# A batch's ranks from one product instead of two: the running counts ride in row 0 of the choices

## The diff under test

Row 0 of `both` no longer holds row 0's own choices but the running counts of all batches before (with an expert's first position, e x N, in them). `earlier` becomes the triangle of the rows behind, with its row 0 all ones, so one product gives every row its rank (counted from the back) plus the running counts. In row 0 of `m2d` stand then the counts of everything but row 0's own choices; DVE adds these (`own0`) and writes the next `base_row`. GpSimd adds the one-hot rows, makes `own0`, and copies `base_row` over row 0 of `both`; it no longer adds to `cum`. The two whole counts come from `first` (row 0 ones, the rest zeros) with `both`.

```diff
...
-        earlier = sb("earlier", [P, P])
+        earlier = sb("earlier", [P, P]); first = sb("first", [P, P])
...
         both = sb("both", [P, E])
-        cum = sb("cum", [P, E])
+        base_row = sb("base_row", [1, E]); own0 = sb("own0", [1, 2, E])
...
-        both_ready = sem("both_ready"); ranked = sem("ranked"); cum_ready = sem("cum_ready")
+        both_ready = sem("both_ready"); ranked = sem("ranked"); cum_ready = sem("cum_ready"); chosen = sem("chosen")
...
                 c = B
                 pool.iota(iota_i[:, c:c + 2], pattern=[[1, 2]], base=2 * N, channel_multiplier=2).then_inc(rcst, 1)
                 pool.iota(iota_i[:, c + 2:c + 2 + E], pattern=[[1, E]], base=0, channel_multiplier=0).then_inc(rcst, 1)
-                pool.iota(iota_i[:, c + 2 + E:c + 2 + 2 * E], pattern=[[N // P, E]], base=0,
+                pool.iota(iota_i[:, c + 2 + E:c + 2 + 2 * E], pattern=[[N, E]], base=0,
                           channel_multiplier=0).then_inc(rcst, 1)
                 c = B + 2 + 2 * E
                 pool.iota(iota_i[:, c:c + MAXT], pattern=[[TILE, MAXT]], base=0, channel_multiplier=0).then_inc(rcst, 1)
                 pool.iota(iota_i[:, c + MAXT:c + MAXT + TILES], pattern=[[1, TILES]], base=0,
                           channel_multiplier=0).then_inc(rcst, 1)
                 pool.wait_ge(rcst, 8)
                 pool.affine_select(out=earlier[:, :], in_=ones[:, :], compare_op=ALU.is_ge, fill=0.0,
-                                   base=-1, pattern=[[1, P]], channel_multiplier=-1).then_inc(rcst, 1)
+                                   base=-1, pattern=[[-1, P]], channel_multiplier=1).then_inc(rcst, 1)
                 pool.tensor_copy(xhat[:, :, D], iota_i[:, 0:B]).then_inc(rcst, 1)
                 pool.tensor_copy(fill[:, :, D], iota_i[:, B:B + 2]).then_inc(rcst, 1)
                 pool.memset(fill[:, :, D + 1], -1.0).then_inc(rcst, 1)
                 pool.tensor_copy(iota_e[:, :], iota_i[:, B + 2:B + 2 + E]).then_inc(rcst, 1)
-
-                pool.tensor_copy(cum[:, :], iota_i[:, B + 2 + E:B + 2 + 2 * E]).then_inc(rcst, 1)
+                pool.tensor_copy(base_row[:, :], iota_i[0:1, B + 2 + E:B + 2 + 2 * E]).then_inc(rcst, 1)
                 pool.tensor_copy(thr[:, :], iota_i[:, c:c + MAXT]).then_inc(rcst, 1)
                 pool.tensor_copy(tile_no[:, :], iota_i[:, c + MAXT:c + MAXT + TILES]).then_inc(rcst, 1)
-                pool.wait_ge(rcst, 16)
+                pool.memset(first[:, :], 0.0).then_inc(rcst, 1)
+                pool.wait_ge(rcst, 17)
+                pool.memset(first[0:1, :], 1.0).then_inc(rcst, 1)
+                pool.memset(earlier[0:1, :], 1.0).then_inc(rcst, 1)
+                pool.wait_ge(rcst, 19)
                 def rstd1_of(b):
                     pool.wait_ge(mean1, b + 1)
...
                 def choices(b):
                     pool.wait_ge(oh_ready, b + 1)
                     before(pool, ranked, b)
+                    pool.tensor_tensor(both[:, :], oh[:, b % 2, 0, :], oh[:, b % 2, 1, :], ALU.add).then_inc(chosen, 1)
+                    before(pool, cum_ready, b - 1)
+                    pool.tensor_tensor(own0[:, b % 2, :], oh[0:1, b % 2, 0, :], oh[0:1, b % 2, 1, :], ALU.add)
+                    pool.wait_ge(chosen, b + 1)
                     before(pool, cum_ready, b)
-                    pool.tensor_tensor(both[:, :], oh[:, b % 2, 0, :], oh[:, b % 2, 1, :], ALU.add).then_inc(both_ready, 1)
+                    pool.tensor_copy(both[0:1, :], base_row[:, :]).then_inc(both_ready, 1)
                 def tag(b):
                     pool.wait_ge(logits_read, b + 1)
                     pool.tensor_copy(xhat[:, b, D + 1:D + 2], idx[:, b % 2, 0:1]).then_inc(tagged, 1)
-                def count(b):
-                    pool.wait_ge(ranked, b + 1)
-                    pool.wait_ge(both_ready, b + 1)
-                    pool.tensor_tensor(cum[:, :], cum[:, :], both[:, :], ALU.add).then_inc(cum_ready, 1)
+                def total():
+                    pool.wait_ge(ranked, B)
+                    pool.wait_ge(cum_ready, B)
+                    pool.tensor_copy(both[0:1, :], base_row[:, :]).then_inc(both_ready, 1)
                 def place(b):
                     pool.wait_ge(row_ready, b + 1)
...
                     if ever(s): shift(s)
                     if ever(s - 3): rstd2_of(s - 3)
                     if ever(s - 7): scatter(s - 7)
-                    if ever(s - 6): count(s - 6)
+                    if s - 6 == B - 1: total()
                     if ever(s - 2): biased_sum(s - 2)
                     if ever(s - 3): router_rows(s - 3)
                     if ever(s - 5): choices(s - 5)
...
                     pe.wait_ge(logits_read, b + 1)
                     pe.wait_ge(both_ready, b + 1)
                     if b == 0:
-                        pe.wait_ge(rcst, 16)
-                    before(pe, cum_ready, b)
+                        pe.wait_ge(rcst, 19)
                     if b == EARLY:
-                        pe.matmul(m2e, ones[:, :], cum[:, :], start=True, stop=True)
-                    pe.matmul(m2d, earlier[:, :], both[:, :], start=True, stop=False)
-                    pe.matmul(m2d, ones[:, :], cum[:, :], start=False, stop=True).then_inc(ranked, 1)
+                        pe.matmul(m2e, first[:, :], both[:, :], start=True, stop=True)
+                    pe.matmul(m2d, earlier[:, :], both[:, :], start=True, stop=True).then_inc(ranked, 1)
                 def second_sum(s):
                     b = s - 3
...
                     mm.then_inc(mixed, 1)
                 def all_counts():
-                    pe.wait_ge(cum_ready, B)
+                    pe.wait_ge(both_ready, B + 1)
                     pe.wait_ge(rank_read, B)
-                    pe.matmul(m2e, ones[:, :], cum[:, :], start=True, stop=True).then_inc(rt_cnt, 1)
+                    pe.matmul(m2e, first[:, :], both[:, :], start=True, stop=True).then_inc(rt_cnt, 1)
                 def p_up(i, c, par):
                     if c == 0:
...
                     dve.wait_ge(logits_read, b + 1)
                     before(dve, both_ready, b - 1)
                     if b == 0:
-                        dve.wait_ge(rcst, 16)
+                        dve.wait_ge(rcst, 19)
                     dve.tensor_tensor(oh[:, b % 2, :, :], iota_e[:, :].unsqueeze(1).to_broadcast([P, 2, E]),
                                       idx[:, b % 2, 0:2].unsqueeze(2).to_broadcast([P, 2, E]),
                                       ALU.is_equal).then_inc(oh_ready, 1)
...
                     upto(dve, x_out, b + 3)
                     dve.wait_ge(oh_ready, b + 1)
                     before(dve, row_ready, b - 1)
+                    dve.tensor_tensor(base_row[:, :], m2d[0:1, :], own0[:, b % 2, :], ALU.add).then_inc(cum_ready, 1)
                     dve.tensor_tensor(rnk[:, b % 2, :, :], oh[:, b % 2, :, :],
                                       m2d.unsqueeze(1).to_broadcast([P, 2, E]), ALU.mult).then_inc(rank_read, 1)
```

## The computation

```python
x = layernorm(x + attention(x, ...))          # 16 heads, scores times a decay
x = layernorm(x + cross_attention(x, ctx, ...))
# ffn
xf = _layernorm(x.reshape(-1, Dd), ln_g, ln_b)
logits = xf @ router_w
scores, idx = jax.lax.top_k(logits, K)        # K = 2 of E = 8
gate = jax.nn.softmax(scores, axis=-1)
gates_e = jnp.zeros((N, E), xf.dtype).at[jnp.arange(N)[:, None], idx].add(gate)
def body(acc, p):
    gcol, g, b, w1, bb1, w2, bb2, wo, bbo = p
    return (acc + gcol[:, None] * _expert(xf, g, b, w1, bb1, w2, bb2, wo, bbo), None)
out, _ = jax.lax.scan(body, jnp.zeros_like(xf), (gates_e.T, eg, eb, W1, b1, W2, b2, Wo, bo))
x = layernorm(x + out)
```

## Baseline

| | us |
|---|---|
| median of 3 runs | 659.1 (658.13 to 659.37) |
| the profiled execution's own time | 660.0 |
| its span in the profile | 658.3 |
| PE busy | 571.1 (87%) |
| DVE busy | 517.6 (79%) |
| ACT busy | 413.3 (63%) |
| POOL busy | 396.9 (60%) |

### Its profile

One profiled execution on the slowest core, in us unless ns is written; L12 is line 12 of the kernel. 1 busy time (PEld: TensorE's weight loads), 2 busy tenths in 40 slices (PEclk: granted clock), 3 DMA queues, 4 the chain that ended last, 5 costly groups with the idle time before them and its releaser, 6 DMA issues. The chain is left out here.

```text
span 658.3 us, 18037 instructions
## 1 busy us (share of the span) xinstructions
PE 571.1 (87%) x5083; PEld 448.8 (68%) x5083; DVE 517.6 (79%) x1572; ACT 413.3 (63%) x1111; POOL 396.9 (60%) x749
## 2 busy tenths in 40 slices
PE   3689999999999999999996789989999999999100
PEld 2256777777776776777674677878889889988100
DVE  1456898889899888888995366888888888887494
ACT  2366888888888888888784333464555555554044
POOL 2562558878878878878788546434444444444263
PEclk9998999999999999999998788999999999999655
DMA  3371212113131121211102334556665666664273
GB/s 96 125 99 34 67 37 76 49 51 86 41 84 54 40 85 50 75 55 50 39 14 78 114 96 148 171 144 187 189 182 180 192 185 178 187 190 137 83 214 103
DMA packets 75648, 70.19 MB, mean 107 GB/s; under 512 B 7808, under 2 KB 58560, under 8 KB 75552
## 3 DMA queue, kind: packets, MB, share of 16 engines
q1 hardware_dynamic: 64784, 55.18, 29.6%
q0 software_dynamic: 5392, 11.01, 5.2%
q10 hardware_dynamic: 5376, 2.85, 1.4%
HBM read 53.85 MB, written 15.17 MB: 105 GB/s over the span
## 5 line engine op out<-in xcount | busy, mean ns | idle before, releaser
L1005 DVE TENSOR_TENSOR sc<-ps_s,decay 128x512 f32<-128x512 f32 x128 | 84.9, 686 | 29.5 <-PE ps_s L670 29.2
L742 PEld LDWEIGHTS ps_t<-wot,hid 128*128 128x128 f32 x624 | 93.9, 194 | 15.9 <-DVE hid L1258 5.0
L483 POOL DMA_INDIRECT expert_out<-yt,dest x78 | 81.1, 1040 | 38.0 <-issue 28.2
L742 PE MATMUL ps_t<-wot,hid 128*128 128x128 f32 x624 | 96.5, 278 | 4.4 <-DVE hid L1258 2.0
L670 PE MATMUL ps_s<-kbd,qT 32*128 32x512 f32 x256 | 76.9, 678 | 10.4 <-DMA kbd<-key_image 5.8
L797 ACT ACTIVATE pT<-ps_t 128x512 f32<-128x512 f32 x128 | 72.7, 593 | 17.1 <-PE ps_t L681 17.1
L926 ACT ACTIVATE x2c<-ps_s,prt 128x256 f32<-128x256 f32 x78 | 36.9, 473 | 69.4 <-PE ps_s L724 58.0
L681 PEld LDWEIGHTS ps_t<-ident,sc 128*128 128x128 f32 x512 | 57.5, 144 | 32.6 <-issue 30.4
L1016 DVE TENSOR_REDUCE rowmax<-sc 128x8 f32<-128x1024 f32 x64 | 78.1, 1220 | 0.7 <-issue 0.3
L882 ACT ACTIVATE sc<-sc,rowmax 128x128 f32<-128x128 f32 x256 | 77.9, 391 | 0.0
L681 PE MATMUL ps_t<-ident,sc 128*128 128x128 f32 x512 | 77.5, 285 | 0.1
(11 more groups left out here) (231 smaller groups left out, 1396.2 us busy)
## 6 DMA issues: line engine op xcount, KB each, us to landing
w2t<-in_L_ffn_W_dram SPq DMA_DIRECT2D x39, 256.0 KB, 2.7
w1t<-in_L_ffn_W_dram SPq DMA_DIRECT2D x39, 256.0 KB, 2.9
wot<-in_L_ffn_Wo_dram SPq DMA_DIRECT2D x39, 256.0 KB, 3.4
kbd<-key_image SPq DMA_DIRECT2D x32, 256.0 KB
xst<-expert_in SPq DMA_DIRECT2D x39, 130.0 KB, 2.1
g<-expert_out SPq DMA_DIRECT2D x32, 128.0 KB, 2.6
key_image<-kT SPq DMA_DIRECT2D x32, 64.0 KB, 2.0
call<-in_ctx_dram SPq DMA_DIRECT2D x8, 256.0 KB, 6.8
```

The source lines that it names most:

```text
L483: pool.indirect_dma_start(ys_dram[:, :], bass.IndirectOffsetOnAxis(ap=dest[:, n, a:a + 1], axis=0), yt[:, par, a, :], None).then_inc(y_out ...
L742: mm = pe.matmul(ps_y(i)[:, a * P:(a + 1) * P], hid[:, par, c, a * P:(a + 1) * P], wot[:, par, c, :], start=(c == 0 and a == 0), stop=(c = ...
L1005: dve.tensor_tensor(sc[:, 2 * (b % 2) + i // 2, j:j + 4, :], ps_s[:, i % 2, :, :], decay[:, :].unsqueeze(1).to_broadcast([P, 4, S]), ALU.m ...
```

## A guess before measuring

The prediction took TensorE, full in the batch loop from 90 to 350 us, as the bound: 659.1 - 5.9 saved in the loop + 1.0 lost in the drain = 654.2 us, with a range of 651.0 to 658.4 us.

## On the chip

Run time went down by 0.56%.

| | before | after |
|---|---|---|
| median of 20 runs each, us | 659.82 (657.57 to 662.55) | 655.64 (653.51 to 659.27) |
| ratio, 95% interval | | 0.9944 (0.993 to 0.9959) |
| the profiled execution's own time, us | 660.0 | 656.88 |
| its span, us | 658.3 | 655.1 |

The account below looks back on a forecast made before the run.

Parts of the forecast that it names:

- TensorE sets the pace of the loop: Batch loop, 90 to 350 us: TensorE is busy 257.91 of 260 us, its waits add up to 2.0 us, none for `both`.
- 0.22 us saved a batch: TensorE in the batch loop: the dropped product with `cum` holds the array for 0.22 us in two passes, read from starts.
- 27 batches that save: Saturated stretch of the loop, batches 0 to 26 or so: 27 times 0.22 us is 5.9 us saved.
- DVE has room for one small operation: DVE in the loop: one added 1x8 operation fits into some 1.1 us idle a batch, slack shrinking to about 0.7.
- GpSimd's two operations are hidden in the loop because TensorE never waits for `both`: GpSimd ahead of the product: two operations of about 0.2 us come in, a 211 ns sum goes; hidden in the loop.
- The strongest way to the other side: Loop keeps its pace as GpSimd and DVE queues lengthen, only drain's loss stays: 660.5 us; slower by over 0.2%: 0.08.
- 1 us lost in the drain, where TensorE waits for `both`: Drain: `both` comes about 0.45 us later against 0.22 us saved, net 0.25 us, three or four times, say 1 us.

## Looking back

### Why the prediction was nearly right in size, and where its steps missed

The main cause of the gain is TensorE's removed product. With a product of zeros put back in its place, and all else as in the changed kernel, the interval of a batch in the loop returned from 9.745 to 9.94 us, exactly that of the kernel before, and the time rose by 0.69% (uncertain by 0.3%), some 4.5 us. Forecast were 654.2 us from 659.1 (a ratio of 0.9926); measured were 655.64 from 659.82 (0.9944, 0.993 to 0.9959). So the pace and the price of the product were right; the count of batches that save, the room on DVE and GpSimd, and the place of the later loss were not.

- **TensorE sets the pace of the loop: right.** It was busy 257.91 of 260 us before and waited 2.0 us.
- **0.22 us saved a batch: 0.20.** The first two intervals after were 9.72 us, the full 0.22; the rest were 9.73 to 9.78, because another chain had come level with TensorE.
- **27 batches that save: this is the term that missed.** It put 5.9 us; the timelines have 4.33 us over the 22 intervals from batch 0 to 22, and from there to batch 28 1.20 us of it are lost again. From batch 22 on the loop runs out and TensorE is not what ends the steps: the next four intervals were 10.40, 10.21, 9.55 and 8.50 us before and 10.35, 10.31, 9.85 and 8.95 after. The stretch "90 to 350 us" was taken as uniform because its share was 99%, while TensorE was busy only 28.08 of its last 30 us.
- **DVE has room for one small operation: it fits, but with almost nothing to spare.** The room of 1.1 us a batch, 0.7 behind the change, was DVE's idle time shared out evenly. What counted was the chain from `xall` on DVE to TensorE's load of `call`: it had 0.45 us of room before and 0.06 us after. With four more of the small sums, 0.28 us, the interval rose by 0.23 us. DVE's busy time rose by 10.9 us between 90 and 350 us, most of it the untouched one-column `nm`, whose 27 instances there took 5.0 us before and 14.3 after.
- **GpSimd's two operations are hidden in the loop because TensorE never waits for `both`: the reason was wrong.** What they delay is not the product but all that GpSimd does behind them. With two more such operations, 0.31 us, the interval rose by 0.32 us and the time by 1.5%, although TensorE still never waited for `both` in the loop (90 to 330 us): it waited 0.36 us a batch for the first normalization's result `x` on ScalarE, which waits for the one-column `nm` on DVE, which ended with GpSimd's 128x1024 shift. In the changed kernel `nm` is held 0.41 us longer than before, and the slack of this chain was 0.39 us. That the additions cost little there was luck of the margin. The strongest way to the other side, saved time taken by the longer queues of GpSimd and DVE, named this mechanism; in the loop 0.025 us a batch of it came true.
- **1 us lost in the drain, where TensorE waits for `both`: the size came out by luck.** The three waits for `both` grew by 0.28 us each, not 0.45, and the batches in which they lie, 28 to 31, took only 0.21 us more. The larger loss, 1.20 us from batch 22 to 28, lies ahead of those waits and was in no term. With the product put back these six batches took 0.35 us more than before, with more work for GpSimd 1.09 and with more for DVE 1.04. So most of this loss came together with the shorter product, and its cause stays open. In the changed kernel the granted clock also dipped there (0.66 of full speed from 325 to 330 us, where it was 1.00 before), but the last two of these runs lost nearly as much with 1.00 from 305 to 350 us, so the dip is not the whole of it. Each figure here rests on one profile.

### What to carry to other kernels

When one engine is full, a removed instruction is worth its time only over the steps in which that engine ends the step; count the steps by their intervals, not by the busy share of a stretch. In the same way an engine's idle share is not its room: look at how long a finished result lies there before its reader starts. Work added to another engine is hidden only if everything behind it in that engine's queue has room too: ask who waits for the operations that come next, and not only who waits for the new one. Once a saving has come level with the next chain, what more is put on that chain is paid in full: here 0.31 us more work in GpSimd's queue cost 0.32 us a batch, and an order of its operations that took 0.11 us longer cost 0.11.

### What the runs showed of the hardware that was not expected

A one-column DVE operation with two inputs in SBUF, `nm`, is held while GpSimd's 128x1024 operation runs. In single instances it took 0.14 us at the tail of it before, 0.55 us in the changed kernel and 0.87 us with GpSimd's extra work, and in the last two it ended within 0.02 us of GpSimd's end; DVE's statistics right ahead of it, with one input, kept their 0.18 us. The hold comes and goes with the overlap inside one kernel too. In the changed kernel one `nm` starts 0.24 us behind the wide operation's end, and the next one early in it:

```profile
325.66 1.90 POOL L409 TENSOR_TENSOR sc<-sc,rowmax 128x1024 f32<-128x1024 f32 x1
...
327.80 0.14 DVE L1048 SCALAR_TENSOR_TENSOR nm<-mv,rs 128x1 f32<-128x1 f32 x1
```

```profile
336.90 1.90 POOL L409 TENSOR_TENSOR sc<-sc,rowmax 128x1024 f32<-128x1024 f32 x1
...
337.21 1.60 DVE L1048 SCALAR_TENSOR_TENSOR nm<-mv,rs 128x1 f32<-128x1 f32 x1
```

The first takes 0.14 us; the second takes 1.60 us and ends within 0.02 us of the wide operation. In all six kernels every `nm` that starts 0.17 us or more ahead of the wide operation's end finishes within 0.02 us behind that end. The Trainium skill, in SBUF — State Buffer, section "Who interferes with whom", says that a DVE instruction with two SBUF inputs contends with a GpSimd instruction that reads SBUF, over a shared pair of ports that is an exclusive lock. The traces agree for the order seen here, GpSimd first. What the hold costs follows from the intervals: as `nm` grew from 554 to 659 and 873 ns, the interval grew by 0.11 and 0.32 us.

A 128x8 product costs 0.22 us in two passes, 0.11 us each, though it has only 8 columns, and products with 128 columns take the same (in the kernel after two of them start at 202.37 and 202.59 us). So these columns don't set it; what both have in common is the load of a 128x128 weight, though no run changed the weight alone. The Trainium skill, in TensorE: Matmul & The Clock Gate, section "LDWEIGHTS (loading the stationary operand)", gives the weight's columns over 1.2 in ns for a load, an estimate of 107 ns for 128; the spacing of 0.11 us a pass in the trace agrees.
